# The last layer's route interleaved with its batch norm and softmax attention

**Trace summary.** How to read it: one execution, slowest core, us unless ns; L and a number is a source line. 1 busy time by engine, 2 the same in 40 slices (tenths; PEclk the granted TensorE clock), 3 DMA queues, 4 the chain that set the end, 5 groups by cost and what they waited for, 6 DMA issues and landing times. The chain is left out here.

```text
span 1567.7 us, 22309 instructions
## 1 busy us (share of the span) xinstructions
PE 1174.7 (75%) x8632; PEld 796.5 (51%) x8632; DVE 936.1 (60%) x1534; ACT 579.9 (37%) x1156; POOL 690.7 (44%) x607
## 2 busy tenths in 40 slices
PE   4145779967688688688888886788878768857865
PEld 3123648855465577444555553733333337635554
DVE  3775943324765111367999995359889949355222
ACT  3013122313377244322444444145566540225221
POOL 0026512332353366152656665139777828030163
PEclk8566999987889799899999998589899978968898
DMA  5901020011000455203000000001111228010242
GB/s 175 370 17 38 1 69 18 26 43 37 1 32 26 135 175 167 82 2 134 2 2 2 2 2 2 1 25 56 81 81 79 83 85 346 35 31 3 68 131 91
DMA packets 49580, 107.98 MB, mean 69 GB/s; under 512 B 6147, under 2 KB 35715, under 8 KB 44326
## 3 DMA queue, kind: packets, MB, share of 16 engines
q1 hardware_dynamic: 38838, 74.65, 13.5%
q0 software_dynamic: 10640, 31.93, 6.0%
HBM read 75.92 MB, written 40.32 MB: 74 GB/s over the span
## 5 line engine op out<-in xcount | busy, mean ns | idle before, releaser
L2147 ACT ACTIVATE work<-banks 128x384 f32<-128x384 f32 x256 | 104.9, 496 | 115.3 <-PE banks L2102 115.3
L493 POOL DMA_INDIRECT slots<-work,slot_of x80 | 78.2, 978 | 146.9 <-SPq L523 68.9
L2182 DVE TENSOR_REDUCE work<-banks 128x3 f32<-128x384 f32 x256 | 124.5, 550 | 23.1 <-PE banks L2079 22.2
L1471 PE MATMUL banks<-work 128*128 128x256 f32 x296 | 78.2, 411 | 39.6 <-DMA work<-in_l_rows,work 39.6
L2169 DVE SCALAR_TENSOR_TENSOR work<-work,const 128x512 f32<-128x512 f32 x128 | 96.1, 792 | 8.7 <-ACT work L2147 8.7
L2208 POOL TENSOR_TENSOR work<-big_b,const 128x256 f32<-128x256 f32 x64 | 51.0, 801 | 100.8 <-PE banks L2102 100.8
L1559 POOL DMA_INDIRECT choice_out<-work x74 | 71.7, 969 | 46.5 <-DVE work L1535 26.0
L2689 POOL TENSOR_TENSOR work<-work 128x2048 f32<-128x2048 f32 x16 | 72.7, 4546 | 25.6 <-DVE work L2655 25.6
L1471 PEld LDWEIGHTS banks<-work 128*128 128x128 f32 x296 | 57.1, 203 | 52.7 <-issue 29.9
L1276 DVE TENSOR_TENSOR work<-work,banks 128x384 f32<-128x384 f32 x64 | 31.2, 488 | 88.2 <-PE banks L1211 76.1
L1288 POOL DMA_INDIRECT choice_out<-work x40 | 38.4, 959 | 93.5 <-DVE work L1268 83.7
(11 more groups left out here) (436 smaller groups left out, 3130.6 us busy)
## 6 DMA issues: line engine op xcount, KB each, us to landing
combine<-big_b SPq DMA_DIRECT2D x16, 1024.0 KB, 3.8
big_a<-combine SPq DMA_DIRECT2D x12, 1024.0 KB, 7.1
work<-choice_out SPq DMA_DIRECT2D x20, 256.0 KB, 4.4
work<-slots SPq DMA_DIRECT2D x37, 130.0 KB, 3.4
big_a<-in_expert_w SPq DMA_DIRECT2D x1, 4096.0 KB, 14.8
big_b<-combine SPq DMA_DIRECT2D x4, 1024.0 KB, 6.0
slots<-in_empty SPq DMA_DIRECT2D x1, 2990.0 KB, 29.0
slots<-in_empty SPq DMA_DIRECT2D x1, 2600.0 KB, 10.6
```

The source lines that it names most:

```text
L493: return pool.indirect_dma_start(core.dram[f"slots{layer}"], bass.IndirectOffsetOnAxis(ap=core.slot_of[:, n:n + 1], axis=0), core.rows_sen ...
L1471: pe.matmul(pair(m)[:, h, :], lhsT=w1[:, m % RING, h, :], rhs=x_t[:, m % 2, :], start=True, stop=True).then_inc(in_ready, 1)
L2147: act.activation(pt[:, w % P_RING, g, :], ps[:, banks_of["turned", n], 0:W3], ACT.Exp).then_inc(exp_ready, 1)
L2182: dve.tensor_reduce(m[:, j, g, :], ps[:, banks_of["score", n], 0:W3].rearrange("p (a k) -> p a k", a=3), AX.X, ALU.max, negate=True).then_ ...
```

**Starting point.**

| | us |
|---|---|
| median of 3 runs | 1566.56 (1563.55 to 1572.72) |
| profiled execution, its own time | 1569.54 |
| its span | 1567.7 |

**Computes.**

```python
x = x + s * g        # for each of the four layers; layer 3:
xn = _layernorm(x)
s = _L3_attn_ref(xn, ...)
g = _silu(_L3_ffn_ref(xn, ...))

def _L3_attn_ref(...):
    Wm_attn = W_attn + (lora_attn_A @ lora_attn_B).reshape(W_attn.shape)
    xa = jnp.einsum('btc,dc->btd', x, Wm_attn)
    mean, var = xa.mean(axis=(0, 1)), xa.var(axis=(0, 1))
    xa = (xa - mean) * jax.lax.rsqrt(var + EPS) * bn_gamma + bn_beta
    q, k, v = jnp.split(xa, 3, axis=-1)
    ...                                  # causal softmax attention, two projections

def _L3_ffn_ref(...):
    s_raw_MN = x_MD @ Wg_DN
    routed = softmax(s_raw_MN[:, :Nr])   # Nr = 7 routed experts, top 1
    shared = softmax(s_raw_MN[:, Nr:])   # 1 shared expert
    ...                                  # gates, then the gated sum over the experts
```

**Change tried.** The route becomes a class whose vector program is a generator: it yields behind each operation, ahead of the wait for it. For the first two route layers it is run through at once, as before. For layer 3 the route's block is gone. TensorE and ScalarE do their route parts first in the batch norm's block; VectorE does four route steps ahead of the weight sums, two behind each of the 12 statistics, nine behind the aggregation, and three in each turn of the softmax attention until none is left. The route's scratch lies in `big_b`, that of the softmax in `big_a`; the turned tokens use two PSUM banks in place of four. The 16 sends move to the shared expert's block.

```diff
+BN_TAIL = 9
+def advance(steps, count):
+    for _ in range(count):
+        next(steps, None)
...
+class Route:
...
+        def then(ins):
+            steps[0] += 1
+            now = steps[0]
+            ins.then_inc(step, 1)
+            yield
+            dve.wait_ge(step, now)
...
+    def tensor_front(self, pe):
...
+        for n in range(TURNS):
+            if n >= len(tokens):
+                pe.wait_ge(self.tokens_ready, n - len(tokens) + 1)
...
 def shared_expert(core, area, y):
...
+        @block.gpsimd
+        def _(pool):
+            pool.wait_ge(core.loaded["slots3"], 16)
+            for n in range(BLK):
+                send_row(pool, core, 3, n).then_inc(rows_in_slots, 16)
+            pool.wait_ge(rows_in_slots, 16 * BLK)
...
 def batchnorm_attention(core):
...
+    r = Route(core, 3, Area(core, core.big_b, at=1024).take,
+              {"logits": 1, "tokens": (2, 3), "before": ps[:, 1, 0:P], "in_block": ps[:, 1, P:2 * P]})
...
         @block.tensor
         def _(pe):
+            r.tensor_front(pe)
             pe.wait_ge(lora_loaded, 64)
...
-        @block.gpsimd
-        def _(pool):
-            pool.wait_ge(core.loaded["slots3"], 16)
-            for n in range(BLK):
-                send_row(pool, core, 3, n).then_inc(rows_in_slots, 16)
-            pool.wait_ge(rows_in_slots, 16 * BLK)
+            r.tensor_count(pe, r.taken, 1)
 
         @block.scalar
         def _(act):
+            r.scalar_front(act)
...
         @block.vector
         def _(dve):
+            steps.append(r.vector(dve))
             dve.wait_ge(core.loaded["w3"], 16)
+            advance(steps[0], 4)
             dve.wait_ge(delta_ready, 1)
...
             for n in range(3 * TURNS):
                 dve.wait_ge(xa_sb, n + 1)
                 dve.bn_stats(...).then_inc(stats_ready, 1)
+                advance(steps[0], 2)
             dve.wait_ge(stats_ready, 3 * TURNS)
             for f in range(3):
                 dve.bn_aggr(...).then_inc(agg_ready, 1)
+            advance(steps[0], BN_TAIL)
             dve.wait_ge(sd_ready, 1)
...
-    causal_softmax(core, area, qkv, scale, shift, y, w("w_proj"), wp)
+    causal_softmax(core, Area(core, core.big_a), qkv, scale, shift, y, w("w_proj"), wp, steps[0])
...
             for i in range(-2, LAST):
                 if i + 2 < BATCH:
                     maxima(i + 2)
+                advance(steps, 2)
                 if 0 <= i + 1 < BATCH:
                     weigh(i + 1)
+                advance(steps, 1)
                 if i + 2 < BATCH:
                     store_v(i + 2)
...
+            for _ in steps:
+                pass
...
         core.end_layer()
-        route(core, 3)
         batchnorm_attention(core)
         gathered_experts(core, 3)
```

More of the change, by code:

```diff
@@ L75 @@
 MASKED = -1e30
+BN_TAIL = 9
+BITS, DIGIT_BITS = 30, 3
+ROUNDS, DIGITS = BITS // DIGIT_BITS, 1 << DIGIT_BITS
 LOG_AND_EXP, SILU_AND_TANH = 6, 18
@@ L220, with __init__ @@
 class Area:
-    def __init__(self, core):
-        self.t, self.at = core.work, 0
+    def __init__(self, core, t=None, at=0, end=None):
+        self.t, self.at = core.work if t is None else t, at
+        self.end = self.t.shape[1] if end is None else end
     def take(self, *shape):
@@ L229, in take @@
         self.at += n
-        assert self.at <= self.t.shape[1], self.at
+        assert self.at <= self.end, self.at
         if len(shape) == 2:
@@ L865, in route @@
 def route(core, layer):
     nc, ps = core.nc, core.ps
[L872 to L899, removed]
+    r = Route(core, layer, Area(core).take, {"logits": 0, "tokens": (5, 6, 7, 1), "rounds": 2, "before": ps[:, 3, 0:P], "in_block": ps[:, 4, 0:P]})
@@ new lines, in _ @@
+            if layer == 1:
+                r.tensor_count(pe, r.taken, 1)
+                return
+            with pe.Fori(0, ROUNDS) as k:
+                pe.wait_ge(r.count_ready, k + 1)
+                pe.matmul(ps[:, 2, 0:E * DIGITS], lhsT=core.c("ones"), rhs=r.counts.rearrange("p e n -> p (e n)"), start=True,
+                          stop=True).then_inc(r.counted, 1)
+            pe.wait_ge(r.count_ready, ROUNDS + 1)
+            pe.matmul(ps[:, 2, 0:E], lhsT=core.c("ones"), rhs=r.part, start=True, stop=True).then_inc(r.counted, 1)
@@ L937, in _ @@
+            r.tensor_count(pe, r.t2, ROUNDS + 2)
+            r.tensor_count(pe, r.t1, ROUNDS + 3)
         @block.scalar
         def _(act):
-            act.wait_ge(shifted, 1)
-            act.activation(prob, logit, ACT.Exp).then_inc(exped, 1)
+            act.wait_ge(r.shifted, 1)
+            act.activation(r.prob, r.logit, ACT.Exp).then_inc(r.exped, 1)
             if layer == 1:
[L942 to L947, removed]
+                r.scalar_second(act)
@@ L949, in _ @@
+            r.store_tokens(act)
         @block.gpsimd
@@ L952, in _ @@
                 pool.memset(core.big_b[:, 0:BLK * HEADS * GP], 0.0)
[L953 to L957, removed]
+            r.pool_copies(pool)
         @block.vector
         def _(dve):
[L961 to L1006, removed]
-                for k in (1, 2, 4):
-                    dve.tensor_copy(b[:, 0:k], a[:, 0:k])
-                    then(dve.tensor_tensor(b[:, k:E], a[:, k:E], a[:, 0:E - k], ALU.add))
-                    a, b = b, (ends_too if a is part else a)
-                then(dve.tensor_tensor(part, ends, part, ALU.subtract))
-                then(dve.scalar_tensor_tensor(base, part.unsqueeze(2).broadcast_to([P, E, BLK]), float(TILE), base, ALU.mult, ALU.add))
-                for c, sel in enumerate(choices):
-                    then(dve.tensor_tensor(t2, sel, base, ALU.mult))
-                    then(dve.tensor_reduce(slot[:, c, :], over(t2), AX.X, ALU.add))
-                    fill_row(c, sel, c if layer == 1 else 1)
-                then(dve.tensor_tensor(passed, core.c("tile_no")[:, 0:NT].unsqueeze(2).broadcast_to([P, NT, EXPERTS]),
-                                       ends[:, 0:EXPERTS].unsqueeze(1).broadcast_to([P, NT, EXPERTS]), ALU.is_ge))
-                then(dve.tensor_reduce(expert_of, passed, AX.X, ALU.add))
-                then(dve.tensor_scalar(expert_of, expert_of, EXPERTS - 1.0, float(P), ALU.min, ALU.mult))
-                then(dve.tensor_scalar(expert_of, expert_of, core.c("own_row")[:, 0:1], None, ALU.add))
-                then(dve.tensor_copy(core.weights_of[:, 0:NT], expert_of))
@@ L1025, in _ @@
-            logits = ps[:, 0, 0:P].rearrange("p (b e) -> p e b", e=E)
-            n = E if layer != 3 else E - 1
-            dve.wait_ge(logits_ready, 1)
-            if layer == 1:
-                dve.wait_ge(core.loaded["rows"], 16 * ROWS)
-                then(dve.tensor_tensor(logit, logits, core.row(3 * P, E * BLK).rearrange("p (e b) -> p e b", e=E), ALU.add))
-            else:
-                then(dve.tensor_copy(logit, logits))
-            then(dve.tensor_reduce(m, over(logit[:, 0:n, :]), AX.X, ALU.max))
@@ L1034, in _ @@
-            if layer == 3:
-                then(dve.tensor_tensor(logit[:, n:E, :], logit[:, n:E, :], logit[:, n:E, :], ALU.subtract))
-            dve.tensor_tensor(logit[:, 0:n, :], logit[:, 0:n, :], bc(m, n), ALU.subtract).then_inc(shifted, 1)
-            dve.wait_ge(exped, 1)
-            then(dve.tensor_reduce(s, over(prob[:, 0:n, :]), AX.X, ALU.add))
-            then(dve.reciprocal(r, s))
-            then(dve.tensor_tensor(prob[:, 0:n, :], prob[:, 0:n, :], bc(r, n), ALU.mult))
-            top(prob, p1, sel1, n)
@@ L1042, in _ @@
-            if layer == 3:
-                then(dve.tensor_tensor(t2[:, 0:n, :], prob[:, 0:n, :], sel1[:, 0:n, :], ALU.mult))
-                then(dve.tensor_reduce(s, over(t2[:, 0:n, :]), AX.X, ALU.add))
-                then(dve.reciprocal(r, s))
-                then(dve.tensor_tensor(gate[:, 0:n, :], t2[:, 0:n, :], bc(r, n), ALU.mult))
-                then(dve.reciprocal(t1[:, n:E, :], prob[:, n:E, :]))
-                then(dve.tensor_tensor(core.shared_gate, prob[:, E - 1, :], t1[:, E - 1, :], ALU.mult))
-                then(dve.memset(sel1[:, n:E, :], 0.0))
-                then(dve.memset(gate[:, n:E, :], 0.0))
-                dve.tensor_copy(taken, sel1).then_inc(count_ready, 1)
-                to_tiles((sel1,))
-                return
@@ L1055, in _ @@
-            then(dve.scalar_tensor_tensor(t2, sel1, -2.0, prob, ALU.mult, ALU.add))
-            top(t2, p2, sel2)
-            if layer == 1:
-                dve.tensor_tensor(q, p2, p1, ALU.subtract).then_inc(shifted, 1)
-                dve.wait_ge(e2, 1)
-                then(dve.tensor_scalar(s, q, 1.0, None, ALU.add))
-                then(dve.reciprocal(w1, s))
-                then(dve.tensor_tensor(w2, q, w1, ALU.mult))
-            else:
-                then(dve.tensor_tensor(s, p1, p2, ALU.add))
-                then(dve.tensor_scalar(s, s, F32_EPS, None, ALU.max))
-                then(dve.reciprocal(r, s))
-                then(dve.tensor_tensor(w1, p1, r, ALU.mult))
```

(76 more changed lines are left out.)

232 lines of the change are left out of this document (added).

**After the run.** Faster: a run takes 0.83% less time than it did.

| | before | after |
|---|---|---|
| median of 8 runs each, us | 1571.22 (1563.55 to 1577.96) | 1558.70 (1554.26 to 1560.11) |
| ratio, 95% interval | | 0.9917 (0.9898 to 0.9937) |
| profiled execution's own time | 1569.54 | 1558.94 |
| its span | 1567.7 | 1556.7 |

The kernel became faster by 0.8%, some 13 us, with an interval of 10 to 16 us. The forecast time of 1558.4 us is met, but the forecast gain of 8.2 us was too small: it was taken from a start of 1566.6 us, and over eight runs the kernel before took 1571.2.

The account below looks back on a forecast made before the run. It took one serial chain, from router matmuls through route, block boundary, LoRA loads and batch norm to softmax, as the bound, no engine full. 16.1 - 7.4 - 0.5 = 8.2 us off 1566.6 gave 1558.4 us, range 1553 to 1565.

Parts of the forecast that it names:

- weight sums start earlier: Batch norm: with loads issued at the block's start, LoRA matmuls follow the transposes; VectorE's weight sums begin 16.1 us earlier.
- route's steps inside the batch norm: Between statistics and before the scale: 10.8 us of route steps enter, VectorE idles only some 3.4 us, giving back 7.4 us.
- softmax, first maxima to last store: Softmax attention: the route's last steps fall into its first three turns, mostly idle time, and cost 0.5 us.
- sends past the end of the shared expert: Shared expert: 16 sends take 20.3 us plus about 2 us to land, inside its 24.2 us; nothing is added.
- The strongest way to lose: Shared expert: sends take 2.1 us each, overrun it by about 11 us, giving 1570 us; ending slower had chance 0.04.

**Why the prediction was right on the side and too small in size.**

The main cause of the gain is that the last layer's route, a chain of 45 small vector steps, no longer stands between the router and the batch norm. Its steps are done between the batch norm's own, and the loads, the sends and the block boundary moved out of the way with it. From the router's first matmul to the batch norm's end the time fell from 45.62 to 31.75 us, 13.87 of the 15.56 us that the layer lost. With everything of the change but the interleaving it was 38.85, so 7.10 of these 13.87 us are the interleaving itself.

In the whole layer the parts are these. The loads issued early and the sends moved out, in the kernel before, took off 5.55 us. Route and batch norm in one block besides, with the steps still in one piece, took off 3.37 more, of which 0.73 lie in the unchanged gathered experts and are scatter. The interleaving took off the last 6.64 us.

That the forecast time of 1558.4 us was met to 0.3 us is luck. The forecast gain was 4.3 us smaller than the 12.5 us between the medians, and its starting point, the median of three runs, lay 4.7 us below that of eight (1566.6 and 1571.2 us), so the two misses cancelled.

The sum, term by term (minus is time gained):

| term | forecast | measured |
|---|---|---|
| weight sums start earlier | -16.1 | -17.17 |
| route's steps inside the batch norm | +7.4 | +3.30 |
| block's end, held by the sends before | 0 | -0.54 |
| softmax, first maxima to last store | +0.5 | -0.89 |
| shared expert up to its last multiplication | 0 | -1.70 |
| sends past the end of the shared expert | 0 | +1.07 |
| gathered experts and store | 0 | +0.37 |
| the layer | -8.2 | -15.56 |

The first step, that the LoRA products follow the transposes and VectorE's weight sums start 16.1 us earlier, was right in its mechanism. Its own rows give 15.8 us: products from 1379.2 and the 2.19 us from their start to that of the weight sums make 1381.4, not 1381.1. Measured, the products started 16.18 us earlier. Another 0.99 us comes from TensorE, which the forecast left as it was: the six and two small matmuls took 1.65 and 0.63 us after 12.23 us of idling, and 0.93 and 0.38 us straight behind the transposes. The granted clock there was 0.50 before and 1.00 after.

The step that failed is the sum's second term, that the route's steps inside the batch norm give back 7.4 us. They gave back 3.30 us. The forecast took the length of the chain, 10.8 us for the steps up to the scale, less 3.4 us of idle time that they would fill. The length is in fact 11.1 us (the last eight steps take 2.5 us, 1387.79 to 1390.31, and not 2.9), but the length of a serial chain is not its work. Where it stood alone VectorE was busy for 8.69 of the 11.07 us from the first sum to the last of those steps. The other 2.38 us were waits: 1.2 us for the counts and some 0.04 us between each operation and the one that needs it. Moved, the steps added only 6.14 us of busy time, mostly because operations that don't need each other overlap. In the route each step starts behind the end of the last, as at 1376.68 + 0.35 and 1377.07. Interleaved, a step that doesn't need its neighbour starts ahead of its end: statistics from 1387.41 take 0.69 us and the step behind them starts at 1388.02. That is some 0.08 us at each of 24 such places, some 2 us in all. The Trainium skill, "VectorE: DVE Perf Modes", section "The DRAIN you can't avoid", says that a next operation that isn't held starts before the pipeline of the last one is empty; the trace agrees, by some 0.08 us for each such pair.

Against the 6.14 us of work stand two savings. The steps filled 1.90 us of idle time, not 3.4, as the wait for the counts came along with them (0.82 us). And the first statistic waited 0.94 us less for its projection, since TensorE ran the first projections at a granted clock of 1.00 where it was 0.50 before. So 6.14 - 1.90 - 0.94 = 3.30 us.

Two things were not seen in the kernel before. The first is the sends. The prediction took its batch norm to be bound by the vector chain alone, and weighed the sends only in their new place. With the loads alone issued early, the batch norm was through 3.8 us sooner and the layer stayed at 199.7 us: the block then ended by the sends, and the softmax's first work came 3.14 us behind the last one's end, 3.13 us in the kernel before. With the loads early and the sends moved, the layer fell by 5.55 us. So moving the sends out is not merely free; without it these 3.8 us of a shorter batch norm were worth nothing.

The second is the clock of TensorE. In the softmax's first third, from the first maxima to the fifth, 10.84 us before and 9.93 after, the granted clock was 0.65 before and 0.75 after; the rest of the softmax took the same time in both. The shared expert's first eight matmuls took 5.37 us before and 3.67 after:

```profile
1449.87 5.37 PE L1336 MATMUL banks<-xn,big_b 128*128 128x512 f32 x8 [1.05 <-PEq L2944]
```

```profile
1439.13 3.67 PE L1395 MATMUL banks<-xn,big_b 128*128 128x512 f32 x8 [1.05 <-PEq L3012]
```

The kernel before, by stretches (length, then busy us and counts of TensorE, its weight loads, VectorE, ScalarE and GpSimd, the granted clock, the DMA share and GB/s):

```profile
1449.87:1451.00 1.13, 1.13 (x2) 0.60 (x3) 0.00 (x0) 1.13 (x1) 0.00 (x0) 0.61 0.00 0
1451.00:1452.00 1.00, 1.00 (x2) 0.34 (x1) 0.00 (x0) 0.40 (x2) 0.00 (x0) 0.50 0.00 0
```

and the changed one at the same place:

```profile
1439.13:1441.00 1.87, 1.87 (x5) 0.91 (x6) 0.00 (x0) 1.84 (x2) 1.05 (x1) 1.00 0.00 0
```

0.50 is 1.2 GHz and 1.00 is 2.4 GHz. TensorE had idled 1.05 us in both cases. The fall shows in the two kernels that keep the sends in the batch norm and in none of the six that don't (3.67 us for these matmuls in each); why is open, as the sends and the softmax's scratch buffer moved together. The 0.89 us that the softmax gained, where 0.5 us were to be lost, go with the clock and not with the steps: with only the sends moved it took 29.38 us without a single route step in it, 29.36 in the change, and 30.25 before. So the steps that did fall into its first turns cost nothing that can be seen. It isn't free for any number: with nine more steps moved there it grew by 0.94 us.

That the sends "just fit" into the shared expert missed by 1.07 us, and it took two things together. The 1.27 us each held, but from the last one's end to the first instruction of the next block it took 3.14 us, where 2 us were allowed for. And the shared expert was through after 22.46 us instead of the 24.16 us that the sends were measured against. The next block began 23.82 us behind the shared expert's first matmul, 24.45 us in the kernel before: beside a shared expert of the old length the sends would have fitted, and of the 1.70 us by which it became shorter they left 0.63. With the sends issued in the softmax the gap behind the last multiplication fell from 1.36 to 0.29 us. The Trainium skill, "DMA: Bandwidth & Descriptors", section "Anatomy of one DMA — SWDGE (gpsimd) path", puts a fixed cost of about 2 us on such a transfer, most of it the receipt of the write. The traces agree on the size, with a median of 2.3 us from issue to landing; what share of it is the receipt no run here shows.

The strongest way to lose, sends of 2.1 us each beside the shared expert's matmuls, did not come: they kept 1.27 us.

The timed gain, 13 us with an interval of 10 to 16, and the 15.56 us of the layer agree. The two spans differ by only 11.0 us because the three layers ahead took 4.56 us longer in the profiled execution of the changed kernel.

**What to carry to other kernels.**

A chain of small dependent operations costs its length where it stands alone, and only the busy time that it adds where it is woven between another's operations: 11.07 and 6.14 us here. Cost the first by start times; for the second take the busy time, 8.69 us here, and expect somewhat less, as neighbours that don't need each other overlap. Before a stretch of a block is shortened, look for the path that runs beside it to the block's end, the indirect transfers on GpSimd above all: if it is as long, the two have to go together. A block that waits for indirect sends is left some 3 us behind the end of the last one's row in the timeline.

**What the runs showed of the hardware.**

- GpSimd's 16 sends took 1.27 us from start to start whatever ran beside them: the batch norm, the softmax attention or the shared expert. From the end of the last one's row to the next block's first instruction it was 3.13 to 3.22 us in six kernels and 3.89 us in one.
- TensorE's granted clock fell to 1.2 GHz at the shared expert's start in two kernels and stayed at 2.4 GHz in six, behind the same 1.05 us of idling. The fall cost 1.70 us in a stretch of 24.
- The three unchanged layers took between 1364.28 and 1373.21 us up to the last layer's router, over the eight profiled kernels: a scatter as large as many changes, which only the times by stage take out.
